# Last context attention: query and key projections of groups three to eight from rounded parts

**Trace summary.** The page is one execution under the profiler, slowest core; times in us unless marked ns, Lnnn a source line. Parts: engine busy times, 40 slices in busy tenths (PEclk is TensorE's granted clock), DMA queues, the critical chain, the costliest instruction groups (busy, mean ns, idle before and its releaser), DMA issues. The chain is left out here.

```text
span 1630.8 us, 23163 instructions
## 1 busy us (share of the span) xinstructions
PE 1539.8 (94%) x7817; PEld 849.5 (52%) x7819; DVE 1097.3 (67%) x2244; ACT 924.1 (57%) x1764; POOL 481.8 (30%) x567
## 2 busy tenths in 40 slices
PE   8999998999998999999989999999988989999998
PEld 3477764457873444444335555555344444545446
DVE  7766764866457788889569888886477435655515
ACT  5432443553345778788468777876325645555613
POOL 0221500130001554654116655654020103333300
PEclk9999999999999999999999999999998999999999
DMA  6000210120010000000254211110175020000000
GB/s 249 0 1 13 85 52 0 39 78 1 27 46 0 20 10 11 11 11 31 103 193 143 88 43 32 45 30 21 46 196 140 22 86 22 24 12 12 1 1 27
DMA packets 40044, 80.45 MB, mean 49 GB/s; under 512 B 4539, under 2 KB 25531, under 8 KB 38235
## 3 DMA queue, kind: packets, MB, share of 16 engines
q1 hardware_dynamic: 39926, 78.97, 15.0%
HBM read 62.08 MB, written 16.78 MB: 48 GB/s over the span
## 5 line engine op out<-in xcount | busy, mean ns | idle before, releaser
L2893 POOL TENSOR_TENSOR work<-work,arena_b 128x512 f32<-128x512 f32 x128 | 168.1, 1316 | 109.5 <-ACT work L2754 109.5
L2844 DVE CUSTOM_DVE_ANT_0 work<-ps,arena_a 128x1024 f32<-128x1024 f32 x128 | 154.6, 1209 | 1.2 <-PE ps L2615 1.2
L2733 ACT ACTIVATE work<-work,small 128x1024 f32<-128x1024 f32 x128 | 146.7, 1146 | 2.5 <-DVE small L2844 2.5
L2628 PE MATMUL ps<-identity,work 128*128 128x128 f32 x1024 | 137.7, 277 | 4.8 <-DVE work L2859 1.1
L2628 PEld LDWEIGHTS ps<-identity,work 128*128 128x128 f32 x1024 | 114.7, 142 | 52.6 <-issue 29.6
L3739 POOL TENSOR_SCALAR ctx_keys<-ctx_keys,small 128x128 f32<-128x128 f32 (+3 forms) x128 | 66.6, 534 | 171.8 <-DVE small L3664 171.8
L2754 ACT ACTIVATE work<-ps 128x512 f32<-128x512 f32 x128 | 76.3, 596 | 56.5 <-PE ps L2628 55.4
L2859 DVE TENSOR_TENSOR work<-ps,arena_b 128x512 f32<-128x512 f32 x128 | 87.8, 686 | 29.2 <-PE ps L2628 28.3
L2615 PE MATMUL ps<-work 96*128 96x512 bf16 x256 | 77.4, 385 | 10.2 <-DVE small L2844 8.3
L3616 ACT ACTIVATE ctx_keys<-ctx_keys,small 128x128 f32<-128x128 f32 (+3 forms) x128 | 70.7, 553 | 28.6 <-DVE small L3656 28.0
L2327 DVE SCALAR_TENSOR_TENSOR work<-work,ps 128x1024 int32<-128x1024 f32 x64 | 77.5, 1212 | 7.6 <-ACT work L2262 7.5
(11 more groups left out here) (475 smaller groups left out, 3596.9 us busy)
## 6 DMA issues: line engine op xcount, KB each, us to landing
work<-parts_k_L_xattn SPq DMA_DIRECT2D x14, 384.0 KB, 4.0
ctx_feat<-in_ctxT SPq DMA_DIRECT2D x2, 2048.0 KB, 20.2
ctx_keys<-in_ctx_keys SPq DMA_DIRECT2D x2, 2048.0 KB, 16.6
arena_a<-in_mask SPq DMA_DIRECT2D x2, 2048.0 KB, 7.6
arena_b<-in_groupT SPq DMA_DIRECT2D x2, 2048.0 KB, 10.3
head_weights<-in_w_L_xattn SPq DMA_DIRECT2D x8, 449.0 KB, 3.3
arena_a<-in_w_l_attn SPq DMA_DIRECT2D x1, 3072.0 KB, 16.2
head_weights<-in_w_L_attn SPq DMA_DIRECT2D x8, 384.0 KB, 3.0
```

Of the source, the lines that this page charges most:

```text
L2628: mm = pe.transpose(t_psum[z][:, kt * P:(kt + 1) * P], prob[i % NP][:, o:o + P], k.iden[:, :])
L2733: act.activation(p, p, ACT.Exp, scale=-1.0, bias=minmax[:, i % 8:i % 8 + 1], accum_out=sums[:, i % 8:i % 8 + 1]).then_inc(*exped.up())
L2844: dve.tensor_tensor_reduce(prob[i % NP], s_psum[i % NS], NEG[:, b, qt, :], -1.0, BIG * 3e8, OP.add, OP.min, minmax[:, i % 8:i % 8 + 1]).th ...
L2893: pool.tensor_tensor(p, p, GT[:, b, 4:8, qt * P:(qt + 1) * P], OP.mult).then_inc(*weighed_pool.up())
```

**Old kernel.**

| what | value |
|---|---|
| device time, median of three runs | 1633.1 us |
| lowest and highest of them | 1632.62 and 1636.01 us |
| the profiled execution: its time, its span | 1632.07 us, 1630.8 us |
| TensorE busy, whole span | 1539.8 us, 94% |
| 1410 to 1460 us: TensorE, VectorE, ScalarE, GpSimd busy | 50.00, 30.39, 27.95, 15.47 of 50 us |
| 1460 to 1520 us: the same | 60.00, 31.87, 31.66, 17.96 of 60 us |
| 1520 to 1560 us: the same | 38.74, 17.61, 21.03, 12.41 of 40 us |
| clock granted to TensorE in these stretches | 1.00 |
| first and last start of a query or key chunk's matmul | 1328.4 and 1519.7 us |

**Computes.**

```python
h = layernorm(x)                               # (2, 512, 256)
q = h @ Wq.T + bq                              # (2, 512, 16 * 64)
k = ctx[:, :512] @ Wk.T + bk
v = ctx[:, :512] @ Wv.T + bv
p = softmax(mask_causal(q @ k.T / 8))          # per head
x = x + (p @ v) @ Wo.T + bo
```

**Change tried.** Inputs and weights of the query and key projections are split into a rounded part (fp32r) and the rest of the subtraction, also in fp32r: x = high + low and W = high + low. A chunk of groups three to eight (g from 2) is then made of six matmul instructions in fp32r instead of two in float32: for each half of the depth W_high x_high, W_low x_high and W_high x_low. GpSimd makes the parts: one of eight tiles of 128 x 512 (two of the normed input and two of the context for each batch row) in each of the loop's steps 1 to 8, and the weights of group g, four operations on 128 x 256 numbers, in step 5 of group g - 2. The parts lie in memory that other buffers have left; so that there is room, the scratch of the rounding of the last weights shrinks from four pieces to one. Groups one and two and all value projections stay as they were.

```diff
+class CausalParts:
+    FIRST = 2
...
+        places = [("extra", 512), ("extra", 1024), ("extra", 1536), ("arena_b", 7680)]
+        self.x_high = [[k.rounded(f"causal_x_high_{n}{c}", *places[2 * n + c], S)[:, :] for c in range(DC)] for n in range(B)]
+        self.x_low = [[k.rounded(f"causal_x_low_{n}{c}", "ctx_feat", c * NT * 2 + n * S2 + S, S)[:, :] for c in range(DC)]
...
+    def split_rows(self, pool, x):
+        n, of, c = x // 4, x // 2 % 2, x % 2
+        raw, high, low = ((self.ctx_raw, self.ctx_high, self.ctx_low) if of else (self.x_raw, self.x_high, self.x_low))
+        pool.tensor_scalar(high[n][c], raw[n][c], 1.0, 0.0, OP.mult, OP.add).then_inc(*self.top.up())
+        pool.wait_ge(*self.top(x + 1))
+        pool.tensor_tensor(low[n][c], raw[n][c], high[n][c].bitcast(F32), OP.subtract).then_inc(*self.rest.up())
+
+    def split_weights(self, pool, g, loaded):
+        y = 2 * (g - self.FIRST)
+        pool.wait_ge(*loaded)
+        for j in range(2):
+            pool.tensor_scalar(self.w_high[g % 2][j], self.w_raw[g % 2][j], 1.0, 0.0, OP.mult, OP.add).then_inc(*self.w_top.up())
+        for j in range(2):
+            pool.wait_ge(*self.w_top(y + j + 1))
+            pool.tensor_tensor(self.w_low[g % 2][j], self.w_raw[g % 2][j], self.w_high[g % 2][j].bitcast(F32),
+                               OP.subtract).then_inc(*self.w_rest.up())
...
 def l3_xattn(k):
     a, w = k.a, k.work
     nh, rows, nk, G = 2, 64, S // P, MHA["L3_xattn"]["groups"]
+    parts = CausalParts(k)
...
-    tern, tmp, piece = k.tern, k.extra[:, 0:2048], lambda p: slice(S * p, S * p + S)
+    tern, tmp, piece = k.tern, k.extra[:, 0:S], lambda p: slice(S * p, S * p + S)
...
+                elif g >= parts.FIRST:
+                    high, low = (parts.x_high, parts.x_low) if what == "q" else (parts.ctx_high, parts.ctx_low)
+                    w_high, w_low = (ws[g % 2][what == "k"] for ws in (parts.w_high, parts.w_low))
+                    if g == parts.FIRST:
+                        pe.wait_ge(*parts.rest(2 * DC * n + DC * (1 + (what == "k"))))
+                    pe.wait_ge(*parts.w_rest(2 * (g - parts.FIRST) + 2))
+                    for c in range(DC):
+                        pe.matmul(ps, w_high[:, c, :], high[n][c], start=c == 0, stop=False)
+                        pe.matmul(ps, w_low[:, c, :], high[n][c], start=False, stop=False)
+                        mm = pe.matmul(ps, w_high[:, c, :], low[n][c], start=False, stop=c == 1)
                 else:
                     src, t0 = (k.Hn, n * S) if what == "q" else (k.ctxT, n * S2)
                     for c in range(DC):
...
+            if 1 <= step < 9:
+                if step == 1:
+                    pool.wait_ge(*ln.out(2))
+                parts.split_rows(pool, step - 1)
+            if step % per == 5 and step // per + 2 < G:
+                g = step // per + 2
+                parts.split_weights(pool, g, w_in[g % 2](g // 2 + 1))
```

More of the change, by code:

```diff
@@ L3438, in l3_attn, with __init__ @@
     gpsimd(k.pool)
+class CausalParts:
+    FIRST = 2
+    def __init__(self, k):
+        self.x_raw, self.ctx_raw = k.pieces(k.Hn.rearrange("p c t -> p (c t)")), [
+            [k.ctxT[:, c, n * S2:n * S2 + S] for c in range(DC)] for n in range(B)]
+        places = [("extra", 512), ("extra", 1024), ("extra", 1536), ("arena_b", 7680)]
+        self.x_high = [[k.rounded(f"causal_x_high_{n}{c}", *places[2 * n + c], S)[:, :] for c in range(DC)] for n in range(B)]
+        self.x_low = [[k.rounded(f"causal_x_low_{n}{c}", "ctx_feat", c * NT * 2 + n * S2 + S, S)[:, :] for c in range(DC)]
+                      for n in range(B)]
+        high = k.rounded("causal_ctx_high", "spare", 0, 2048)
+        low = k.rounded("causal_ctx_low", "spare", 2048, 1536)
+        self.ctx_high = [[view(high, (2 * n + c) * S, S) for c in range(DC)] for n in range(B)]
+        self.ctx_low = [[view(low, c * S, S) for c in range(DC)],
+                        [view(low, 2 * S, S), k.rounded("causal_ctx_low_b", "arena_b", 6656, S)[:, :]]]
+        q_high = [k.rounded("causal_wq_high_0", "spare", 3584, 2 * P), k.rounded("causal_wq_high_1", "norm_parts", 0, 2 * P)]
+        k_high = [k.rounded(f"causal_wk_high_{g}", "arena_b", 7168 + 2 * P * g, 2 * P) for g in range(2)]
+        w_low = [k.rounded(f"causal_w_low_{g}", n, 0, 4 * P) for g, n in enumerate(("head_weights", "head_weights_2"))]
+        self.w_high = [[view(t[g], 0, 2, P) for t in (q_high, k_high)] for g in range(2)]
+        self.w_low = [[view(w_low[g], 256 * j, 2, P) for j in range(2)] for g in range(2)]
+        self.w_raw = [[view(k.wst[g], 256 * j, 2, P) for j in range(2)] for g in range(2)]
+        self.top, self.rest, self.w_top, self.w_rest = k.signals("pool", 4)
+    def split_rows(self, pool, x):
[13 more added lines that the diff above has]
+                               OP.subtract).then_inc(*self.w_rest.up())
@@ L3715, in round_weights @@
             p, op = divmod(x, 3)
-            part, src = tmp[:, piece(p % 4)], k.WB[:, 2560 + S * p:2560 + S * p + S]
+            part, src = tmp, k.WB[:, 2560 + S * p:2560 + S * p + S]
             dve.wait_ge(*ternary(11 + x))
```

**Predicted.** The prediction took TensorE, busy without a gap, to bound the kernel where the change acts: 1633.1 - 8.4 for 24 cheaper chunks + 0.9 for delayed weighting and new waits = 1625.6 us, range 1622.5 to 1630.0.

**After the run.** Change in run time: -0.54%.

| | before | after |
|---|---|---|
| median, us | 1634.55 (4 runs, 1632.62 to 1638.71) | 1625.74 (4 runs, 1623.23 to 1626.46) |
| ratio of after to before, 95% interval | | 0.9946 [0.9929, 0.9963] |
| span of the profiled execution, us | 1630.8 | 1621.9 |

A forecast was written before the change was run, and what follows sets the result against it.

The forecast's parts named there:

- TensorE bounds the stretch: Groups three to eight's chunks: TensorE never rests there, so 0.35 us less for each chunk shortens the kernel.
- The size of the gain: Query and key chunks of groups three to eight: 1.37 us instead of 1.72 each, 8.4 us for 24.
- GpSimd's 29 us of new work: Splits on GpSimd, 2.0 us for each of eight tiles and 2.4 for each group's weights, fit behind its weighting.
- The first steps lose something: First steps of the loop: tile splits delaying a weighting, and new waits, cost 0.9 us.
- The other side: First eight steps: GpSimd's splits delay the weighting by their full length, 16 us, about 1640.7 us; chance of slower 0.05.
- one weighting without slack: Weighting ending at 1443.44 us, just before its transposes at 1443.50: tile splits can delay it a microsecond or so.
- its base of 1633.1 us: Whole kernel: the time before the change from which the forecast subtracted its gain and added its loss.
- its net gain of 7.5 us: Whole kernel: 8.4 us gained from cheaper chunks, less 0.9 us for delayed weighting and new waits.

The follow-up runs named there:

- four products: The changed kernel with the product of high weights and the rest of the input left out, four fp32r matmuls a chunk instead of six: 1619.23 us.

**Why the prediction was right.**

The forecast was 1625.6 us with a range of 1622.5 to 1630.0; 1625.74 was measured. Point by point:

- **TensorE bounds the stretch, so what a chunk gets cheaper comes off the end.** Right, and it is the main cause: a query or key chunk of groups three to eight takes 1.41 us on TensorE's path where it took 1.72, and the groups that make four such chunks are 1.26 to 1.32 us shorter (group two, which has part of the loss below, 0.89 us), 7.7 us over six groups once that loss is set aside (165.57 us for groups two to seven before, 157.89 with the cheaper products and four tile splits moved out of the way: 7.68, so 0.32 us for each of 24 chunks). With the splits left in and float32 products put back, the kernel took 1635.22 us against 1635.61 before, and its groups three to seven ran as long as before to 0.01 us: the gain hangs on the products alone.
- **The size of the gain: six matmuls at 0.228 us make 1.37 us, so 8.4 us for 24 chunks.** Slightly too large. The price was taken from the last stage, where four matmuls on rounded parts take 0.91 us; here one takes 0.235 us and the chunk 1.41. The 24 chunks gave 7.7 us, not 8.4.
- **GpSimd's 29 us of new work fit into its idle time.** Right outside the first steps: splits of 0.62 + 1.27 us for a tile and about 2.1 us for a group's weights (from 1353.86 to 1356.00) were estimated at 2.0 and 2.4, and with the splits in and the float32 products put back, the groups that only split weights ran as long as before. GpSimd is busy 21.25 of the 50 us from 1410 to 1460, where it was 15.47, and VectorE's masking did not suffer: 23 of its 128 instructions run while a split does, and each takes what the same one took before, to 0.01 us.
- **The first steps lose something, 0.9 us taken off.** Right in size, 0.8 us, and in where it falls, but only part of the reason was seen. The forecast named one weighting without slack, with the weights' split over by then and a tile's split pushing it back. That came: the weights' split ended at 1356.00 us, a tile's split held the weighting up until 1358.63, and TensorE waited 0.98 us in place of 0.57. What it missed is the weighting before that one. There the weights' split, behind a tile's split in the same step, held the weighting up until 1356.00, 2.3 us after its input was there; TensorE waited 0.34 us in place of none, and the next tile's split began late as well. The forecast let a tile's split fit behind every weighting because a step lasts 3.3 us. That is near the mean of the later groups (27.46 us for eight steps, 3.43 each), but six of the eight tile splits and the first weights' split begin before group two does, and the eight steps of group one take 22.63 us before, 2.83 each. With four tile splits moved later, the extra waits were gone and the loop was 0.81 us shorter.
- **The other side, 16 us of splits on the path and 1640.7 us.** It did not come: of the eight tile splits of 1.9 us, and the weights' split among them, only 0.8 us in all reached TensorE.

So the loop of this stage became 6.9 us shorter: 7.7 gained, 0.8 lost. That the medians differ by 8.8 us lies inside the interval of 6.0 to 11.6 us; the two traces differ by 8.9 us, and 2.1 of them arise ahead of the loop, where both kernels run the same instructions. That the forecast hit the median to 0.2 us is therefore luck, though the mechanism is not: its base of 1633.1 us came out at 1634.55 with one more run (1.45 us too low), its net gain of 7.5 us was 0.6 too large, and the medians lie 1.9 us further apart than the loop explains, which made up for both. The cause of these 1.9 us is not shown.

The Trainium skill bears on two of these points. Its page "FP8 and Floating Point Precision", section "TensorE Precision Notes", says that true float32 goes through the array in four passes. By that two float32 matmuls are eight passes; if each of the six others is one, which is assumed here, an estimate of 6/8 = 0.75 of the time follows. The trace has 1.41/1.72 = 0.82: the direction agrees, but one of the six takes 0.235 us where an eighth of the float32 chunk is 0.215. Its page "GPSIMD Engine Reference", section "Key points", says that GpSimd shares its memory interfaces with VectorE and contends with VectorE's instructions that run in a mode with two ports or have two inputs in that memory. The masking has one input there and the other in PSUM, and it kept its length beside the splits. A cost does show elsewhere, and in the kernel before too: of VectorE's 24 scalings in that memory for the rounding of the last weights, one took 0.69 us where the others of its line took 0.48, and one 0.80 in place of 0.42, both started while GpSimd's weighting ran; others that did so took at most 0.03 us more. After, no such scaling overlaps a split by more than 0.14 us, so what a split would cost it is not shown.

**What to carry to other kernels.**

Where an engine is busy without a gap in a stretch, a change of its work there can be priced by the chain of waits, instruction by instruction: 0.31 us less for a chunk on that chain came back as 0.32 us a chunk in the length of the groups, 24 times. Before adding work to an engine that is idle for half the time, look at the shortest steps (2.83 us in the mean of group one here, against 3.43 later) and not at the mean one, since in an in-order queue the new work stands ahead of what others wait for. And measure a change of half a per cent by landmarks inside the trace: the start of the loop alone moved by up to 6.6 us between kernels that are the same up to there.

**What the runs showed of the hardware that was not expected.**

- An fp32r matmul of 128 x 128 by 512 columns came every 0.23 us when others of its kind went before it, but the first of a chunk, right after float32 transposes, started 0.32 us ahead of the second (1420.82 and 1421.14 in the timeline after). On the chain of waits it still counts 0.24 us.
- The load of weights for it was no faster than in float32: 187 to 193 ns against 186 to 193.
- With four products the emptying of the chunk's bank became the limit at two of four chunks. After the six-product change the margin there is already small: VectorE ends the emptying at 1423.80 us and the next chunk's first matmul starts at 1424.03.
